# A two-layer graph network: more edge tiles by one-row transfers, with byte offsets made in advance

### What does this kernel compute?

```python
h = relu(layernorm(x))
# layer 0: gated messages; every edge needs a row of its source node
edge_input = concat([h[src], edge_attr])
messages = gelu(edge_input @ mW1 + mb1) @ mW2 + mb2
gates = sigmoid(gelu(edge_input @ gW1 + gb1) @ gW2 + gb2)
aggregated = segment_sum(messages * gates, dst)
x = x + layernorm(h + update(concat([h, aggregated]))) * ln_g + ln_b
h = relu(layernorm(x))
# layer 1: mean and maximum over neighbours; again a row per edge
h_mean = segment_sum(h[src], dst) / max(deg, 1)
h_max = segment_max(relu(h @ W_pool + b_pool)[src], dst)
x = x + leaky_relu(batch_norm(h @ W_self1 + h_mean @ W_neigh1)
                   + batch_norm(h @ W_self2 + h_max @ W_neigh2))
```

### Which lines change?

The number of direct tiles per phase goes from 25 to 33, so that GpSimd gathers 797 tiles per phase in place of 805. At the start GpSimd multiplies all node numbers of these tiles by the length of a row in bytes, once for each table, and the transfers of a row use byte views of the table and the buffer with these offsets. The split of a tile's rows goes from 56 on SP and 72 on ACT to 63 and 65. In phase 1 one transfer brings the masks of two groups into neighbouring slots.

```diff
-N_DIRECT = 25
-DIRECT = [(NG - 4) * (n + 1) // N_DIRECT for n in range(N_DIRECT)]
+N_DIRECT = 33
+DIRECT = [LEAD + (NG - 4 - LEAD) * (n + 1) // N_DIRECT for n in range(N_DIRECT)]
-SP_ROWS, ACT_ROWS, PER_LOAD, EARLY = 56, 72, 24, 3
+SP_ROWS, ACT_ROWS, PER_LOAD, EARLY = 63, 65, 24, 3
...
+        direct_nodes = sb("direct_nodes", [N_DIRECT, P], I32)
+        direct_offsets = sb("direct_offsets", [N_DIRECT, 2, P], I32)
+        direct_bytes = direct_rows[:, :, :].bitcast(mybir.dt.uint8)
+        table_bytes = [t[:, :].rearrange("(a n) f -> a (n f)", a=1).bitcast(mybir.dt.uint8) for t in (table0, table1)]
...
-            table, width = ((table0, ROW0), (table1, ROW1))[phase]
+            width = 4 * (ROW0, ROW1)[phase]
...
-                        direct_src[0:1, n % 3, first + i:first + i + count], engines=[kind], min_val=0, max_val=N - 1,
-                        skip_runtime_bounds_check_because="sources are node numbers")[1]
+                        direct_src[0:1, n % 3, first + i:first + i + count], engines=[kind], min_val=0,
+                        max_val=(N - 1) * width, skip_runtime_bounds_check_because="sources are node numbers")[1]
-                engine.dma_start(direct_rows[to:to + 1, n % 2, 0:width],
-                                 table[bass.ds(nodes[kind][i % PER_LOAD], 1), :]).then_inc(landing[n % 2], 16)
+                engine.dma_start(direct_bytes[to:to + 1, n % 2, 0:width],
+                                 table_bytes[phase][0:1, bass.ds(nodes[kind][i % PER_LOAD], width)])\
+                      .then_inc(landing[n % 2], 16)
...
+            sp.dma_start(direct_nodes[:, :], src_direct).then_inc(nodes_loaded, 16)
...
-                sp.dma_start(direct_src[0:1, n % 3, :], src_direct[n:n + 1, :]).then_inc(direct_loaded[phase][n % 3], 16)
+                sp.dma_start(direct_src[0:1, n % 3, :], direct_offsets[n:n + 1, phase, :]).then_inc(direct_loaded[phase][n % 3], 16)
...
+            sp.wait_ge(offsets_made, 2)
...
-            def load_mask(at):
-                wait(sp, scan_done, at - RING + 1)
-                sp.dma_start(stream[0:D, at % RING, :],
-                             same_dst[at * CHUNK:(at + 1) * CHUNK].partition_broadcast(D))\
-                  .then_inc(mask_loaded[at % RING], 16)
+            def load_masks(pair):
+                wait(sp, scan_done, 2 * pair + 2 - RING)
+                half = pair % 2
+                sp.dma_start(stream[0:D, 2 * half:2 * half + 2, :].rearrange("p a b -> p (a b)"),
+                             same_dst[2 * pair * CHUNK:2 * (pair + 1) * CHUNK].partition_broadcast(D))\
+                  .then_inc(mask_loaded[half], 16)
...
-                if at >= RING:
-                    load_mask(at)
+                if at >= RING and at % 2 == 0:
+                    load_masks(at // 2)
...
+            pool.wait_ge(nodes_loaded, 16)
+            for phase, width in enumerate((ROW0, ROW1)):
+                nc.gpsimd.tensor_scalar(direct_offsets[:, phase, :], direct_nodes[:, :], 4 * width, None, ALU.mult)\
+                  .then_inc(offsets_made, 1)
...
-                    wait(dve, mask_loaded[slot], (turn + 1) * 16)
+                    wait(dve, mask_loaded[slot // 2], (turn + 1) * 16)
```

More of the change, by code:

```diff
@@ L281, in gnn @@
         tail_loaded = sem("tail_loaded")
+        nodes_loaded = sem("nodes_loaded")
+        offsets_made = sem("offsets_made")
         tail_rows = sems("tail_rows", 2)
@@ L323, in gnn @@
         self_kept = sem("self_kept")
-        mask_loaded = sems("mask_loaded", RING)
+        mask_loaded = sems("mask_loaded", 2)
         index1_loaded = sems("index1_loaded", RING)
@@ L529, in _ @@
                 load_sources(n, 1)
-            for at in range(RING):
-                load_mask(at)
+            for pair in range(2):
+                load_masks(pair)
             sp.wait_ge(ones_made, GROUP)
```

### Where does the old version spend its time?

How to read it: one execution, slowest core, us unless ns; L and a number is a source line. 1 busy time by engine, 2 the same in 40 slices (tenths; PEclk the granted TensorE clock), 3 DMA queues, 4 the chain that set the end, 5 groups by cost and what they waited for, 6 DMA issues and landing times. The chain is left out here.

```text
span 2244.2 us, 55506 instructions
## 1 busy us (share of the span) xinstructions
PE 1650.3 (74%) x9003; PEld 1223.4 (55%) x9003; DVE 1627.5 (73%) x7012; ACT 571.2 (25%) x1705; POOL 1601.7 (71%) x1726
## 2 busy tenths in 40 slices
PE   6788777777777787777876776667666776666676
PEld 5455455544545554554546666556665666656652
DVE  6567666666766666666757888777887878878777
ACT  5222222222222222222642222222222222222213
POOL 4777777777777777775657777777777777777732
PEclk9999999999999999999878889998999989999987
DMA  6333333333333333332134444444444444444431
GB/s 212 97 98 98 97 97 97 93 101 98 93 97 98 97 97 97 97 97 76 43 90 119 125 127 122 129 122 127 126 122 126 121 128 125 123 126 126 125 87 63
DMA packets 157805, 243.50 MB, mean 109 GB/s; under 512 B 55407, under 2 KB 102793, under 8 KB 157449
## 3 DMA queue, kind: packets, MB, share of 16 engines
q0 software_dynamic: 77280, 158.78, 26.4%
q1 hardware_dynamic: 72532, 78.25, 11.4%
q10 hardware_dynamic: 7637, 2.94, 0.6%
HBM read 226.50 MB, written 13.26 MB: 107 GB/s over the span
## 5 line engine op out<-in xcount | busy, mean ns | idle before, releaser
L677 POOL DMA_INDIRECT rows<-table,indices x805 | 761.1, 946 | 259.5 <-issue 246.0
L628 POOL DMA_INDIRECT rows<-table,indices x805 | 761.3, 946 | 255.3 <-issue 255.0
L809 ACT ACTIVATE ends<-ps,is_end 128x96 f32<-128x96 f32 x832 | 215.6, 342 | 789.8 <-PE ps L1027 600.0
L1297 DVE TENSOR_TENSOR_SCAN scanned<-stream,ps 96x512 f32<-96x512 f32 x208 | 252.4, 1213 | 161.5 <-PE ps L1019 156.3
L1191 DVE TENSOR_SCALAR onehot<-ps,dst_rel,gate 128x128 f32<-128x128 f32 x832 | 338.0, 407 | 43.2 <-DVE gate L1181 36.8
L1007 PE MATMUL ps<-onehot,ends 128*96 128x128 f32 x1664 | 255.7, 302 | 112.5 <-ACT ends L809 100.3
L1276 DVE TENSOR_SCALAR onehot<-ps,dst_rel 128x128 f32<-128x128 f32 x832 | 283.4, 341 | 53.5 <-PE ps L1035 48.1
L897 PE MATMUL ps<-w_edge,stream 128*128 128x384 f32 x832 | 308.0, 493 | 2.4 <-ACT edge_work L751 2.4
L915 PE MATMUL ps<-rows,ident 128*128 128x384 f32 x416 | 188.1, 534 | 159.0 <-DMA rows<-table,indices 158.6
L1007 PEld LDWEIGHTS ps<-onehot,ends 128*96 128x96 f32 x1664 | 216.6, 182 | 145.7 <-ACT ends L809 132.1
L1019 PE MATMUL ps<-ident,rows 128*96 128x128 f32 x806 | 147.9, 312 | 183.6 <-DMA rows<-table,indices 181.9
(11 more groups left out here) (125 smaller groups left out, 1538.7 us busy)
## 6 DMA issues: line engine op xcount, KB each, us to landing
stream<-same_dst SPq DMA_DIRECT2D x208, 192.0 KB
direct_rows<-table ACTq DMA_DIRECT2D x1800, 0.8 KB
direct_rows<-table ACTq DMA_DIRECT2D x1800, 0.8 KB
rows<-table,indices POOLq DMA_INDIRECT x1610
direct_rows<-table SPq DMA_DIRECT2D x1410, 0.8 KB
direct_rows<-table SPq DMA_DIRECT2D x1410, 0.8 KB
stream<-in_edge_attr_t SPq DMA_DIRECT2D x52, 256.0 KB
table<-rows SPq DMA_DIRECT2D x13, 386.0 KB, 3.2
```

Source lines behind the costliest of these rows:

```text
L628: nc.gpsimd.indirect_dma_start(rows[:, slot, j * ROW0:(j + 1) * ROW0], None, table0[:, :], bass.IndirectOffsetOnAxis(ap=indices[:, at % (4 ...
L677: nc.gpsimd.indirect_dma_start(rows[:, slot, j * ROW1:(j + 1) * ROW1], None, table1[:, :], bass.IndirectOffsetOnAxis(ap=indices[:, at % (4 ...
L1297: nc.vector.tensor_tensor_scan(scanned[:, slot % 2, :], stream[0:D, slot, :], ps[0:D, slot % 2, :], 0.0, ALU.mult, ALU.max).then_inc(scan_ ...
```

### What were the times without the change?

| what | before |
| --- | --- |
| time, median of 3 runs | 2245.09 us (2243.76 to 2249.26) |
| profiled execution, its own time | 2246.22 us |
| its span | 2244.2 us |
| granted TensorE clock, mean | 0.927 |
| busy share: PE, VectorE, ScalarE, GpSimd | 74%, 73%, 25%, 71% |
| one-row transfers, two phases: ACT, SP | 3600, 2820 |
| indirect gathers, two phases | 1610 |
| mask transfers | 208 of 192 KB |

### What was predicted before the run?

GpSimd was taken to bound both edge phases: 16 gathers fewer at 1.25 us save 20 us, the start adds 1 to 3 us, narrow fits may return a few; forecast 2228 us, 8 times in 10 between 2222 and 2243 us.

### Faster or slower?

New time over old: 1.2996, so slower.

| what | before | after |
| --- | --- | --- |
| time, median | 2244.43 us (4 runs) | 2917.17 us (2914.32 to 2920.23, 4 runs) |
| ratio | | 1.2996, 95% interval 1.2977 to 1.3015 |
| span of the profiled execution | 2244.2 us | 2913.9 us |
| granted TensorE clock, mean | 0.927 | 0.799 |
| indirect gathers | 1610 | 1594 |

The account below looks back on a forecast made before the run.

Parts of the forecast that it names:

- GpSimd bounds both phases: Both edge phases: 805 gathers each, one every 1.25 us, set the time; 8 fewer per phase take 20 us off.
- Making the byte offsets at the start: Before the first stage: loading 33 x 128 node numbers and two small GpSimd multiplications add 1 to 3 us.
- A row issue on ACT: ACT's queue: offsets made in advance drop a multiplication per issue, from 0.35 us a row to 0.28 to 0.31 us.
- The strongest way to end slower: Byte view saves nothing; ACT needs 32 us per 29.4 us tile: 2410 us, or about 2315; any slower end 0.09.
- Narrow fits: ACT and SP barely keep pace with direct tiles; a few microseconds may return as TensorE waits for direct rows.
- Three loads of row numbers: ACT's register loads for each direct tile: about 3 us a tile, by estimate.
- ACT fits narrowly: ACT delivers its 65 rows of a direct tile within 29.4 us, at 0.28 to 0.31 us a row.
- the break-even in the prediction's own sum: ACT's highest row price that keeps pace: 29.4 us less activations and 3 us of loads, over 65 rows: 0.31 us.
- SP fits: SP's queue per direct tile: 63 rows at about 0.33 us, 21 us, plus loads and three mask transfers, within 29.4 us.

### Why was the prediction wrong?

The main cause of the measured 2917 us is the address from which ACT loads its register values. For each direct tile ACT and SP load the row numbers (byte offsets after the change) from one list in SBUF into registers, at most 24 at a time, and issue a transfer per row. The new split of 63 rows on SP and 65 on ACT moved the start of ACT's part of the list from byte 224 to byte 252, which is no multiple of 16, and each load of 24 registers went from 1.67 to 5.30 us. With one unused word that puts the start at byte 256, all else of the change kept, the kernel took 2258.9 us; and the kernel before, with nothing but its split changed to 57 and 71 rows (byte 228), took 2744.9 us where it had taken 2244.4 us. The arithmetic nearly closes as well: the three loads of a tile cost ACT 5.3 + 5.3 + 3.9 = 14.5 us where cheap ones cost 1.7 + 1.7 + 1.5 = 4.9 us, and 9.6 us x 33 tiles x 2 phases is 634 us of the 658 us that the unused word gave back.

ACT's activations stood behind these loads in its program, TensorE waited for the activations, and GpSimd for the ring slots that TensorE frees.

- **GpSimd bounds both phases, and 16 gathers fewer are worth 20 us.** Right for the kernel before: 805 gathers, one every 1.251 us, fill its phases of 1005.6 and 1006.9 us. It held as long as ACT kept up, which it did not.
- **Making the byte offsets at the start costs 1 to 3 us.** Right: the first gather starts at 45.5 us, before at 44.0 us.
- **A row issue on ACT falls from 0.35 to between 0.28 and 0.31 us.** Right in kind, at the edge in size: read as the forecast read it, the issue fell to 0.303 us, but that reading leaves out the step to the first transfer, and from one issue to the next it fell from 0.37 to 0.31 us. In that, 37 ns of register arithmetic per transfer went away.
- **The strongest way to end slower is a byte view that saves nothing, with ACT at 32 us a tile and 2410 us in all.** It did not happen: the row issue got cheaper. The time went far past it through another term, the loads. That ACT, if it ran late, would hold up the whole phase was right in kind.
- **Narrow fits come back as waits of TensorE for the direct rows.** They did not: the slow kernel's TensorE has no idle time ahead of a product that reads direct rows. It waited for ACT's activations, 458.5 us in phase 1 for those that write `ends`.
- **Three loads of row numbers cost ACT about 3 us a tile.** This is the step that failed. The forecast rests it on no row, and no run shows 3 us: before the change the three loads took 3 x 1.67 = 5.0 us, after it 14.5 us. ACT then needs about 65 x 0.31 + 14.5 = 34.7 us for issuing alone where GpSimd leaves it 29.4 us. With the rest of its program a tile took 40.0 us (two equal places in the timeline, 605.6 and 645.6 us), and 33 x 40 = 1320 us is close to the phases of 1348 and 1326 us.
- **ACT fits narrowly.** Wrong even with cheap loads. With 4.9 us for the loads the break-even in the prediction's own sum is (29.4 - 6.4 - 4.9) / 65 = 0.28 us a row, and a row takes 0.31 us. With the unused word, so with cheap loads, the kernel took 2258.9 us with 33 tiles, 14 us more than before, and 2243.5 us with 25, no different from before. And with 68 rows on ACT (loads as cheap, 60 rows on SP) it took 2286 us.
- **SP fits.** Nothing showed SP as the limit. Its loads begin at byte 0 of the list and stayed at about 1.6 us. Whether SP could take more rows than 63 was not tried.

The Trainium skill, "SBUF — State Buffer", Operand start alignment, asks that an operand start at a multiple of its element size, 4 bytes for int32, and says that this is about legality and not about speed. Bytes 252, 248 and 228 all meet it, and the loads there ran as allowed: the traces agree. They took 3.2 times as long as those from byte 224.

### What carries over to other kernels?

A list that a sequencer loads registers from should begin, for each engine's part and for each load, at a multiple of 16 bytes; when a split is retuned, look at the start address that it moves. Count the register loads and row issues of an engine's queue as work of that engine, read from the trace like any other row: "busy" leaves them out. In the slow kernel ACT is busy for 571 of 2914 us, while its 4290 row issues at 0.31 us and its 198 loads come to about 2290 us. Moving work off the bounding engine is worth its price only up to the slack of the engine that takes it.

### What did the runs show of the hardware?

The price of a register load by where its part of the list begins, counted from the start of the list, medians of ACT's loads (all of 24 registers at byte 224, two in three of them elsewhere):

| start of ACT's part, byte | 224 | 228 | 240 | 248 | 252 | 256 |
| --- | --- | --- | --- | --- | --- | --- |
| load, us | 1.674 | 5.310 | 1.675 | 5.302 | 5.296 | 1.659 |

One rule, fitted to these loads, comes within about 0.2 us of the medians of all of them, the shorter ones too: about 0.37 us plus 0.205 us for each piece, where a piece is four registers if the load begins at a multiple of 16 bytes, and one register if not or for what is left over. It gives 0.78 us for 8 registers from an aligned byte (SP's shortest before: 0.772), 1.60 for 24, 3.86 for 17 from byte 444 (ACT's shortest after: 3.897) and 5.29 for 24 from a byte that is not aligned. It does worst for a tile's second load of 24 from an aligned byte, whose median goes up to 1.78 us, and for 17 from byte 448, 1.54 us for 1.40. That the chip reads in such pieces is inferred from these durations, and where the list itself begins in SBUF no trace shows. SP showed the same for a count that is no multiple of four: its loads of 15 registers took 1.65 us in the median, as much as 24. No run started a load of SP at an unaligned byte. The Trainium skill, "DMA: Bandwidth & Descriptors", Latency and other measured facts, gives a floor of about 0.6 us for a `tensor_load`; the shortest here, 0.772 us for 8 registers, lies above it, so the trace agrees.
